# The image stage of an early-fusion block: new instruction orders, guard additions on ScalarE, Newton steps with PSUM operands, and no dummy products on TensorE

## The chip, the core and the metric

The kernel runs on one core of one Trainium2 chip. A core has five engines that run side by side, each with its own instruction queue in order: TensorE (matmul, rows PE; its weight loads PEld), VectorE (DVE), ScalarE (ACT), GpSimd (POOL) and SyncE (SP), which here only starts DMAs. They meet at semaphores. The metric is the device time of one execution in microseconds, as the median of the runs.

## What is computed

64 images of 3x224x224 are cut into 196 patches each, normalised and projected to 192 features; 128 text tokens are appended, so an image has 324 tokens. Then a selective scan (16 states per feature) and a mixture of experts (128 experts, the best 6 per token, plus a shared one) are added, each behind a layer norm.

```python
pn = (p - mu) * rsqrt(var + 1e-5) * ln_w + ln_b          # patches, 768 values each
h = concat([pn @ W + b + pos_emd, txt], axis=1)          # 64 x 324 x 192
x = layernorm(h)
B, C = split(x @ W_bc.T + b_bc)                          # 16 + 16
delta = softplus((x @ W_1.T + b_1) @ W_d.T + b_d)
state = exp(delta * A) * state + delta * B * x           # along the 324 tokens
h = h + sum(state * C)
x = layernorm(h)
sig = sigmoid(x @ Wg.T); choice = sig + e_bias           # best 6 of 128
w = 2.5 * sig[chosen] / (sum(sig[chosen]) + 1e-20)
out = h + shared(x) + sum(w * expert(x))                 # silu(x @ G) * (x @ U) @ D
```

## The kernel before

The program has a preparation, an **image stage** (`phase1`) and an expert stage (`phase2`). The change touches the image stage and, by a few instructions, the preparation.

The image stage works on pairs of images: 32 pairs, 648 tokens each. Its work on a pair is cut into pieces with a name and a number. The list `ORDER` gives each engine one fixed row of pieces, `(name, lag, number)`: in body i the engine does that piece for pair i - lag. So one body holds work on six pairs at once, from the embedding of a pair two ahead (lag -2) to the last products of a pair three behind (lag 3). `run_bodies` writes the first five bodies and the last six out and runs the others in a loop that holds two bodies, so an engine meets the loop's end once in two pairs. No scheduler moves anything: an engine takes its row as it stands and waits at semaphores.

The pieces that matter here:

- `emb_a`, `emb` (embedding products and sums), `emb_stats`, `emb_scale` (their normalisation), `ln1_*` and `ln2_*` (the layer norms), `x1_turn`, `x2_turn` (transposes), `bc_values`, `step`, `softplus` (what the scan needs).
- `decay` k on ScalarE (three Exp), `fill_b` k on GpSimd, `scan` k and `fill_c` k on VectorE, and the additions of `fill_c` on GpSimd, for the 16 states; `resid` adds the result.
- `gate`, `choose`, `weigh`, `count` (the choice of experts and running counts).
- `up_g` k, `up_u` k for k = 0 to 7: the shared expert. TensorE multiplies for `up_g`, ScalarE takes the Silu (`ag`), TensorE multiplies for `up_u`, VectorE multiplies both (`inter`). One pair of PSUM banks serves all of it, so the steps run in turn. `down_a`, `down` k are the products behind it and need all eight `inter`.
- `warm`: two products of the identity with a weight tile whose result nobody reads, eight times per pair.

ScalarE evaluates functions from table sets. `up_g` loads the set with Silu, `to_exp` the one with Exp and Ln; where an activation needs another set than the one loaded, the compiler puts a load ahead of it.

The inverse roots of the normalisations go by a guess and one Newton step: VectorE adds EPS to the variance (L706), ScalarE takes exp(-0.5 ln v) (L517, L519), VectorE does the step in `newton` (L651 to L653). The weights of the chosen experts go through L738 to L741: a sum, + 2e-20, a reciprocal, times 2.5. All of it lies in SBUF. The scans work in PSUM, in two regions `state_ps` of two banks each, of which 52 columns are unused.

Of the kernel before, what the change touches and what calls it, by code (L numbers as in the profile page):

```python
# [52 lines left out]
def wait(eng, sem, value):  # L53

    if not (isinstance(value, int) and value <= 0):
# [16 lines left out]
    "act": (
        ("decay", 0, 0), ("decay", 0, 1), ("down", 3, 0), ("decay", 0, 2), ("emb_a", -2, 0), ("resid", 1, 0), ("down", 3, 1), ("decay", 0, 3),
        ("emb_stats", -1, 0), ("decay", 0, 4), ("resid", 1, 1), ("down", 3, 2), ("up_g", 2, 0), ("decay", 0, 5), ("resid", 1, 2), ("decay", 0, 6),
        ("to_exp", 2, 0), ("count", 2, 0), ("ln2_stats", 1, 0), ("up_g", 2, 1), ("count", 2, 1), ("to_exp", 2, 1), ("emb_a", -2, 1), ("emb", -2, 0),
        ("ln2_apply", 1, 0), ("decay", 0, 7), ("ln1_stats", -1, 0), ("up_g", 2, 2), ("to_exp", 2, 2), ("x2_turn", 1, 0), ("ln1_apply", -1, 0),
        ("decay", 0, 8), ("decay", 0, 9), ("x2_turn", 1, 1), ("up_g", 2, 3), ("x2_turn", 1, 2), ("emb", -2, 1), ("to_exp", 2, 3), ("decay", 0, 10),
        ("x1_turn", -1, 0), ("up_g", 2, 4), ("x1_turn", -1, 1), ("to_exp", 2, 4), ("x1_turn", -1, 2), ("decay", 0, 11), ("decay", 0, 12),
        ("bc_values", -1, 0), ("up_g", 2, 5), ("gate", 1, 0), ("decay", 0, 13), ("gate", 1, 1), ("to_exp", 2, 5), ("step", -1, 0), ("decay", 0, 14),
        ("decay", 0, 15), ("step", -1, 1), ("up_g", 2, 6), ("to_exp", 2, 6), ("step", -1, 2), ("softplus", -1, 0), ("up_g", 2, 7), ("to_exp", 2, 7)  # L80
    ),
    "dve": (
        ("choose", 2, 0), ("choose", 2, 1), ("choose", 2, 2), ("scan", 0, 0), ("fill_c", 0, 0), ("scan", 0, 1), ("fill_c", 0, 1), ("scan", 0, 2),
        ("weigh", 2, 0), ("fill_c", 0, 2), ("scan", 0, 3), ("scan", 0, 4), ("fill_c", 0, 3), ("weigh", 2, 1), ("fill_c", 0, 4), ("up_u", 2, 0),
        ("ln2_stats", 1, 0), ("scan", 0, 5), ("find_a", 2, 0), ("ln2_apply", 1, 0), ("emb_scale", -1, 0), ("fill_c", 0, 5), ("up_u", 2, 1),
        ("ln1_stats", -1, 0), ("find", 2, 0), ("scan", 0, 6), ("ln1_apply", -1, 0), ("fill_c", 0, 6), ("scan", 0, 7), ("fill_c", 0, 7), ("up_u", 2, 2),
        ("scan", 0, 8), ("fill_c", 0, 8), ("scan", 0, 9), ("up_u", 2, 3), ("fill_c", 0, 9), ("scan", 0, 10), ("fill_c", 0, 10), ("up_u", 2, 4),
        ("scan", 0, 11), ("fill_c", 0, 11), ("scan", 0, 12), ("fill_c", 0, 12), ("scan", 0, 13), ("fill_c", 0, 13), ("up_u", 2, 5), ("scan", 0, 14),
        ("fill_c", 0, 14), ("up_u", 2, 6), ("emb_stats", -2, 0), ("scan", 0, 15), ("fill_c", 0, 15), ("up_u", 2, 7)
    ),  # L90
# [1136 lines left out]
```

## Time and profile before

| | |
|---|---|
| median of 3 runs | 4213.53 us (4209.94 to 4214.15) |
| profiled execution | 4215.05 us, span 4213.1 us |
| TensorE busy | 3809.9 us (90%) |
| VectorE | 3271.8 us (78%) |
| GpSimd | 3019.3 us (72%) |
| ScalarE | 2639.2 us (63%) |

The image stage fills about the first 3,130 us of the span, the expert stage the rest. The shares are averages over both; in the image stage all engines but SyncE work side by side. In the views below a time is counted from the span's start, a group is one line of the program with one shape, and what stands in brackets behind a row is idle time of the engine just before it and what ended it. "issue" is idle time for which the profile shows no other engine.

### The profile page before, as it was taken

The numbers are of one execution on the slowest core, as the hardware profiler recorded it, in microseconds if no ns is written. First come the engines' busy times: TensorE is split into PE (matmuls) and PEld (weight loads), VectorE is DVE, ScalarE is ACT, GpSimd is POOL, SyncE is SP. The second block draws the span as 40 slices with busy tenths as digits, with TensorE's granted clock in tenths as the row PEclk, the third lists the DMA queues.
The fourth block names the chain that finished last, engine by engine and source line by source line (L and its number), as shares of the span: only waits on it lengthen the run. The fifth ranks groups of instructions, "written<-read, shape, count | busy, mean of one in ns | idle before, by whom it ended". The sixth has DMA issues, their size and how long they took to land. (4 is left out here: it accounts for less than half of the span.)

```text
span 4213.1 us, 74856 instructions
## 1 busy us (share of the span) xinstructions
PE 3809.9 (90%) x22114; PEld 2893.5 (69%) x22114; DVE 3271.8 (78%) x5523; ACT 2639.2 (63%) x4838; POOL 3019.3 (72%) x1609
## 2 busy tenths in 40 slices
PE   3469999999999999999999999998887999999998
PEld 2346666766666666666666666666556999999997
DVE  1788888888888888888888888888614777777774
ACT  1468888778888777888878788877641222222222
POOL 0887888887888888788788788888503666666665
PEclk8669999999999999999999999999998999999999
DMA  3333333333333333333333332332106888888886
GB/s 84 89 82 85 84 92 97 82 94 99 85 85 90 92 92 88 94 85 91 97 80 94 92 93 79 93 83 77 48 13 155 209 208 208 207 209 208 208 208 140
DMA packets 245582, 473.55 MB, mean 112 GB/s; under 512 B 41693, under 2 KB 164129, under 8 KB 245269
## 3 DMA queue, kind: packets, MB, share of 16 engines
q1 hardware_dynamic: 205840, 429.90, 38.0%
q0 software_dynamic: 36864, 37.98, 5.9%
q8 instruction: 157, 2.57, 0.3%
q10 hardware_dynamic: 2564, 1.82, 0.2%
q14 instruction: 157, 1.28, 0.1%
HBM read 404.99 MB, written 64.56 MB: 111 GB/s over the span
## 5 line engine op out<-in xcount | busy, mean ns | idle before, releaser
L508 POOL TENSOR_TENSOR y<-y,state 128x972 f32<-128x972 f32 x448 | 1015.0, 2266 | 340.2 <-DVE state L669 331.0
L487 POOL TENSOR_TENSOR state<-du,b_rows 128x972 f32<-128x972 f32 x512 | 1189.1, 2336 | 3.0
L663 DVE TENSOR_TENSOR_SCAN ps<-ps,state 128x972 f32<-128x972 f32 x512 | 1113.6, 2181 | 61.6 <-ACT ps L531 48.1
L531 ACT ACTIVATE ps<-delta,a_neg 128x324 f32<-128x324 f32 x1536 | 727.2, 521 | 320.2 <-DVE state L669 259.7
L669 DVE TENSOR_TENSOR state<-ps,c_rows 128x972 f32<-128x972 f32 x512 | 597.9, 1168 | 35.2 <-DVE ps L663 0.5
L1043 POOL DMA_INDIRECT out_rows<-yo,scatter_idx x256 | 369.5, 1443 | 298.0 <-DVE scatter_idx L1126 239.6
L783 PE MATMUL ps<-ws_d,inter 116*98 116x192 f32 (+1 forms) x3072 | 536.2, 328 | 17.7 <-issue 13.4
L783 PEld LDWEIGHTS ps<-ws_d,inter 116*98 116x98 f32 (+1 forms) x3072 | 498.4, 174 | 25.7 <-issue 18.8
L755 DVE TENSOR_TENSOR inter<-ag,ps 116x648 f32<-116x648 f32 x256 | 211.5, 826 | 314.2 <-PE ps L768 314.1
L765 PE MATMUL ps<-x2f,ws_u 128*116 128x324 f32 x1024 | 341.2, 456 | 51.3 <-ACT ag L639 49.3
L765 PE MATMUL ps<-x2f,ws_g 128*116 128x324 f32 x1024 | 335.8, 451 | 28.0 <-DVE inter L755 22.4
L1174 PE MATMUL e_ps<-w_down,e_inter 116*96 116x192 f32 x2048 | 354.2, 326 | 0.7 <-DVE yo L1124 0.7
L641 ACT ACT_TABLE_LOAD x256 | 328.4, 1283 | 7.3
L636 ACT ACT_TABLE_LOAD x256 | 328.4, 1283 | 4.4
L1105 DVE TENSOR_TENSOR e_inter<-e_ag,e_ps 116x384 f32<-116x384 f32 x256 | 141.9, 554 | 238.0 <-ACT e_ag L1069 234.9
L1034 POOL DMA_INDIRECT xg<-token_rows,gather_idx x256 | 248.9, 972 | 106.6 <-issue 86.0
L1174 PEld LDWEIGHTS e_ps<-w_down,e_inter 116*96 116x96 f32 x2048 | 322.8, 163 | 1.4 <-issue 1.3
L1064 ACT ACTIVATE tw<-logit 96x2 f32<-96x2 f32 x128 | 26.1, 204 | 432.5 <-DVE logit L1114 432.5
L851 PE MATMUL ps<-w_tok,x_in 128*98 128x194 f32 x1536 | 296.5, 344 | 0.0
L765 PEld LDWEIGHTS ps<-x2f,ws_u 128*116 128x116 f32 x1024 | 167.9, 181 | 155.5 <-ACT ag L639 91.8
L1069 ACT ACTIVATE e_ag<-e_ps 116x384 f32<-116x384 f32 x256 | 125.7, 491 | 222.7 <-PE e_ps L1166 213.3
L851 PEld LDWEIGHTS ps<-w_tok,x_in 128*98 128x98 f32 x1536 | 254.1, 173 | 3.2
(174 smaller groups left out, 7339.0 us busy)
## 6 DMA issues: line engine op xcount, KB each, us to landing
b_rows<-bc_rows SPq DMA_DIRECT2D x256, 324.0 KB, 5.0
c_rows<-bc_rows SPq DMA_DIRECT2D x256, 324.0 KB, 5.6
w_lo<-in_we_up SPq DMA_DIRECT2D x128, 348.0 KB
w_down<-in_we_down SPq DMA_DIRECT2D x128, 336.0 KB
x_in<-in_x SPq DMA_DIRECT2D x32, 1176.0 KB, 7.9
w_hi<-in_we_up SPq DMA_DIRECT2D x256, 116.0 KB
image_cnt<-running_counts SPq DMA_DIRECT2D x256, 81.0 KB
w_lo<-in_we_up SPq DMA_DIRECT2D x128, 116.0 KB
```

The lines of the kernel that those rows point to most:

```text
L487: nc.gpsimd.tensor_tensor(b.state[n % 4][:], b.du[t.p][:], row, ALU.mult).then_inc(input_ready, 1)
L508: nc.gpsimd.tensor_tensor(y, y, b.state[n % 4][:], ALU.add).then_inc(y_added, 1)
L531: ins = nc.scalar.activation(to[:, c * L:c * L + L], b.delta[t.p][:, c, :], ACT.Exp, scale=b.a_neg[:, c, k:k + 1])
L636: nc.scalar.preload_act_table_set(SILU_SET)
L641: nc.scalar.preload_act_table_set(EXP_SET)
L663: nc.vector.tensor_tensor_scan(s, s, b.state[k % 4][:].rearrange("p a t -> p (a t)"), 0.0, ALU.mult, ALU.add).then_inc(scan_done, 1)
L669: nc.vector.tensor_tensor(b.state[k % 4][:], state_ps[k % 2].rearrange("p (a t) -> p a t", a=3), row, ALU.mult).then_inc(c_used, 1)
L765: nc.tensor.matmul(gu_ps[:, q], weights[:, 0, cols], b.x2f[t.p][:, q, :], start=True, stop=False)
L783: mm = nc.tensor.matmul(sums[0:ROWS[k], D * q:D * q + D], b.inter[:, j, q, OFF[k]:OFF[k] + ROWS[k]], b.ws_d[:, j, :], start=(j == 0), stop ...
L851: mm = nc.tensor.matmul(sums[0:98, 196 * c:196 * c + D + 2], b.x_in[:, k, f, at], b.w_tok[:, f, :], start=(f == 0), stop=(f == PC - 1))
L1043: nc.gpsimd.indirect_dma_start(out, bass.IndirectOffsetOnAxis(ap=scatter_idx[t.p][:, q:q + 1], axis=0), yo[t.p][:, q, :], None, compute_op ...
L1174: mm = nc.tensor.matmul(down_ps[:, D * q:D * q + D], inter[t.p][:, f // 2, f % 2, HALF * q:HALF * q + HALF], w_down[t.q][:, f, :], start=( ...
```

## The change

Five things, all in the image stage:

- New rows in `ORDER` for all five engines. The bodies are cut at another place: the eighth `up_g` and `up_u`, the last four scans of a pair and softplus stand in the next body.
- The EPS of the two layer norms and the sum and product on the experts' weights move from VectorE to ScalarE, as Identity activations with a bias from a small tile. The weights' factor is now 1 / (sum/2.5 + 2e-20/2.5): a sum on VectorE, one activation (`den`), one reciprocal (`factor`).
- `newton` keeps its intermediate values in the unused columns of the scan's PSUM region whose scan VectorE has done and not yet read (`held`), and has one instruction more, or two for a layer norm, whose result goes to SBUF and PSUM both. `emb_stats` does the same with as many instructions as before.
- `warm` and `find`: the eight `warm` are left out; `find`, which is done once, stands elsewhere.
- Three new semaphores for the handovers, and two small constants filled in the preparation.

```diff
     "pe": (
-        ("down_a", 3, 0), ("down", 3, 0), ("resid", 1, 0), ("down_a", 3, 1), ("down", 3, 1), ("resid", 1, 1), ("down_a", 3, 2), ("down", 3, 2),
+        ("up_u", 3, 7), ("down_a", 3, 0), ("down", 3, 0), ("down_a", 3, 1), ("down", 3, 1), ("resid", 1, 0), ("up_g", 2, 0), ("resid", 1, 1),
...
     "act": (
-        ("decay", 0, 0), ("decay", 0, 1), ("down", 3, 0), ("decay", 0, 2), ("emb_a", -2, 0), ("resid", 1, 0), ("down", 3, 1), ("decay", 0, 3),
+        ("up_g", 3, 7), ("to_exp", 2, 0), ("softplus", 0, 0), ("down", 3, 0), ("emb_a", -2, 0), ("decay", 0, 0), ("emb_stats", -1, 0),
...
     "sp": (
-        ("load_b", 0, 1), ("load_x", -2, 0), ("store_out", 3, 0), ("store_out", 3, 1), ("load_c", 0, 1), ("load_b", 0, 2), ("store_out", 3, 2),
+        ("load_b", 0, 0), ("load_x", -2, 0), ("store_out", 3, 0), ("load_b", 0, 1), ("store_out", 3, 1), ("store_out", 3, 2), ("store_mid", 2, 0),
...
-        ("load_c", -1, 0)
+        ("load_txt", -1, 0), ("load_c", 0, 2), ("load_b", 0, 2), ("load_c", 0, 3), ("load_b", 0, 3), ("bc_values", -1, 0), ("load_c", -1, 0),
+        ("load_c", -1, 1)
...
+def held(piece):
+    before = [(kind, k) for kind, _, k in ORDER["dve"]]
+    before = before[:before.index(piece)]
+    open_scans = [k for kind, k in before if kind == "scan" and ("fill_c", k) not in before]
+    return open_scans[-1] % 2
...
+                    elif kind == "den":
+                        act.wait_ge(den_summed, t.v + 1)
+                        nc.scalar.activation(b.top8[:, :, 1], b.top8[:, :, 0], ACT.Identity, bias=b.small[:, 1:2], scale=1.0 / SCALE).then_inc(den_scaled, 1)
                     elif kind in ("ln1_stats", "ln2_stats"):
                         m = int(kind[2]) - 1
+                        act.wait_ge(ln_mean[m], t.v + 1)
+                        nc.scalar.activation(stat[:, m + 1, 4, :], b.mean_var[m][:, :, 1], ACT.Identity, bias=b.small[:, 0:1]).then_inc(ln_var[m], 1)
                         rsqrt_guess(m + 1, 128, 6, ln_var[m], ln_log[m], ln_r0[m], t)
...
-                link(nc.vector.tensor_tensor(s[:, 0, :], s[:, 5, :], s[:, 5, :], ALU.mult))
-                link(nc.vector.scalar_tensor_tensor(s[:, 1, :], s[:, 0, :], -0.5, s[:, 4, :], ALU.mult, ALU.mult))
-                link(nc.vector.scalar_tensor_tensor(s[:, 3, :], s[:, 1, :], 1.5, s[:, 5, :], ALU.add, ALU.mult))
-                return s[:, 3, :]
+                p = [spare[held(piece)][0:rows, 8 * q:8 * q + cols] for q in range(4)]
+                link(nc.vector.tensor_scalar(p[0], s[:, 5, :], -0.5, None, ALU.mult))
+                link(nc.vector.tensor_tensor(p[1], p[0], s[:, 5, :], ALU.mult))
+                link(nc.vector.tensor_tensor(p[2], p[1], s[:, 4, :], ALU.mult))
+                if to is None:
+                    nc.vector.scalar_tensor_tensor(s[:, 3, :], p[2], 1.5, s[:, 5, :], ALU.add, ALU.mult)
+                    to = p[3]
+                link(nc.vector.scalar_tensor_tensor(to, p[2], 1.5, s[:, 5, :], ALU.add, ALU.mult))
+                return to
...
-                        nc.vector.tensor_scalar(stat[:, m + 1, 4, :], b.mean_var[m][:, :, 1], EPS, None, ALU.add).then_inc(ln_var[m], 1)
...
-                            link(nc.vector.tensor_scalar(den, den, 2e-20, None, ALU.add))
-                            link(nc.vector.reciprocal(b.top8[:, :, 1], den))
-                            nc.vector.tensor_scalar(b.x2[:, :, :, D], b.top8[:, :, 1].rearrange("p (b k) -> p b k", b=2), SCALE, None, ALU.mult).then_inc(factor_ready, 1)
+                            nc.vector.tensor_reduce(den, b.ch[:], AX.X, ALU.add).then_inc(den_summed, 1)
+                    elif kind == "factor":
+                        dve.wait_ge(den_scaled, t.v + 1)
+                        nc.vector.reciprocal(b.x2[:, :, :, D], b.top8[:, :, 1].rearrange("p (b k) -> p b k", b=2)).then_inc(factor_ready, 1)
```

Three places show what the rows of `ORDER` do to the instructions. The first is ScalarE at the guess of the first layer norm. Before, it stands behind a `decay`, and `up_g` 2 (`ag`) follows:

```order
L531 ACTIVATE ps<-delta,a_neg 128x324 x3
L517 ACTIVATE stat<-stat 128x6
L519 ACTIVATE stat<-stat 128x6
L636 ACT_TABLE_LOAD
L638 REGISTER_ALU
L639 ACTIVATE ag<-ps 116x648
L641 ACT_TABLE_LOAD
```

ScalarE at the same work after:

```order
L658 ACT_TABLE_LOAD
L660 REGISTER_ALU
L661 ACTIVATE ag<-ps 116x648
L569 ACTIVATE stat<-mean_var,small 128x6
L533 ACT_TABLE_LOAD
L533 ACTIVATE stat<-stat 128x6
L535 ACT_TABLE_LOAD
L535 ACTIVATE stat<-stat 128x6
L56 REGISTER_ALU
L547 ACTIVATE ps<-delta,a_neg 128x324 x3
```

The guess now stands behind the Silu, with a guard ahead of it and a table load for each of its two functions.

The second place is TensorE around the second `count` (`upto`, `mask`), with the embedding products (`x_sq`, `w_tok`) and `up_g` 1 (`ws_g`). Before:

```order
L829 MATMUL ps<-upto,mask 128x128
L765 MATMUL ps<-x2f,ws_g 116x324 x2
L768 MATMUL ps<-x2f,ws_g 116x324 x2
L56 REGISTER_ALU
L829 MATMUL ps<-upto,mask 128x324 x4
L829 MATMUL ps<-upto,mask 128x226
L829 MATMUL ps<-upto,mask 128x128
L847 MATMUL ps<-ones,x_sq 98x2 x6
L851 MATMUL ps<-w_tok,x_in 98x194 x6
```

TensorE there after:

```order
L874 MATMUL ps<-ones,x_sq 98x2 x6
L878 MATMUL ps<-w_tok,x_in 98x194 x6
L56 REGISTER_ALU
L856 MATMUL ps<-upto,mask 128x324 x4
L856 MATMUL ps<-upto,mask 128x226
L856 MATMUL ps<-upto,mask 128x128
L792 MATMUL ps<-x2f,ws_g 116x324 x2
L795 MATMUL ps<-x2f,ws_g 116x324 x2
```

The second count now stands ahead of `up_g` 1.

The third is TensorE at the end of the `up` chain, from a dummy (L834, L835) ahead of the eighth `up_u` (`ws_u`) to the first `down` (`ws_d`). Before:

```order
L834 MATMUL ps<-w_tok,ident 128x324
L835 MATMUL ps<-w_tok,ident 128x162
L870 REGISTER_ALU
L765 MATMUL ps<-x2f,ws_u 116x324 x2
L768 MATMUL ps<-x2f,ws_u 116x324 x2
L56 REGISTER_ALU
L834 MATMUL ps<-w_tok,ident 128x324
L835 MATMUL ps<-w_tok,ident 128x162
L56 REGISTER_ALU
L780 REGISTER_ALU
L783 MATMUL ps<-ws_d,inter 98x192 x8
```

TensorE there after:

```order
L792 MATMUL ps<-x2f,ws_g 116x324 x2
L795 MATMUL ps<-x2f,ws_g 116x324 x2
L897 REGISTER_ALU
L792 MATMUL ps<-x2f,ws_u 116x324 x2
L795 MATMUL ps<-x2f,ws_u 116x324 x2
L56 REGISTER_ALU
L807 REGISTER_ALU
L810 MATMUL ps<-ws_d,inter 98x192 x8
```

Nothing stands between the products any more, where the two dummies stood.

## Rows read from the trace of the kernel before

**Rows 1.** Busy time by stage: start:end, length, engines' busy us (instructions), clock, DMA.

```profile
1000.00:1400.00 400.00, 377.49 (x2047) 272.29 (x2048) 347.69 (x485) 316.86 (x543) 330.63 (x150) 0.99 0.34 92
```

**Rows 2.** ScalarE in order of time, three pairs: start us, length us, instruction.

```profile
1502.92 0.53 ACT L569 ACTIVATE cnt<-ps,run 128x324 f32<-128x324 f32 x1
...
1553.80 1.28 ACT L636 ACT_TABLE_LOAD   x1
1555.09 0.71 ACT L639 ACTIVATE ag<-ps 116x648 f32<-116x648 f32 x1
...
1592.23 0.53 ACT L569 ACTIVATE cnt<-ps,run 128x324 f32<-128x324 f32 x1
...
1643.08 1.28 ACT L636 ACT_TABLE_LOAD   x1
...
1685.91 0.53 ACT L569 ACTIVATE cnt<-ps,run 128x324 f32<-128x324 f32 x1
```

**Rows 3.** TensorE, and one row of ScalarE, in order of time in stretch one.

```profile
1558.87 2.84 PE L783 MATMUL ps<-ws_d,inter 116*98 116x192 f32 x16
...
1564.81 0.81 PE L796 MATMUL ps<-h,ident 98*98 98x192 f32 x4
...
1568.72 0.49 PE L785 MATMUL ps<-h,ident 98*98 98x192 f32 x2
...
1588.16 1.30 PE L765 MATMUL ps<-x2f,ws_g 128*116 128x324 f32 x4
...
1590.13 0.88 PE L829 MATMUL ps<-upto,mask 98*128 98x324 bf16 x6
...
1565.01 0.49 ACT L553 ACTIVATE h<-ps 98x384 f32<-98x384 f32 x1 [3.41 <-PE ps L785]
```

**Rows 4.** VectorE, TensorE and ScalarE in order of time, at the loop's end.

```profile
1557.99 0.83 DVE L755 TENSOR_TENSOR inter<-ag,ps 116x648 f32<-116x648 f32 x1 [1.49 <-PE ps L768]
...
1650.24 3.10 DVE L718 SCALAR_TENSOR_TENSOR ch<-gt,e_bias 128x768 f32<-128x768 f32 x1 [2.14 <-issue]
...
1649.38 2.84 PE L783 MATMUL ps<-ws_d,inter 116*98 116x192 f32 x16 [1.14 <-issue]
...
1648.08 2.81 ACT L531 ACTIVATE ps<-delta,a_neg 128x324 f32<-128x324 f32 x6 [1.70 <-POOL delta L498]
```

**Rows 5.** VectorE's groups, 1000 to 2600 us: count, busy us, mean ns, idle before.

```profile
L741 DVE TENSOR_SCALAR x<-top 128x6 f32<-128x6 f32 x18 | 34.9, 1940 | 0.6
L706 DVE TENSOR_SCALAR stat<-mean_var 128x6 f32<-128x6 f32 x35 | 29.7, 848 | 1.2
...
L739 DVE TENSOR_SCALAR top<-top 128x6 f32<-128x6 f32 x18 | 27.7, 1540 | 0.6
...
L651 DVE TENSOR_TENSOR stat<-stat 128x6 f32<-128x6 f32 x34 | 5.1, 149 | 0.0
```

**Rows 6.** ScalarE's groups over the whole span.

```profile
L641 ACT ACT_TABLE_LOAD x256 | 328.4, 1283 | 7.3
...
L626 ACT ACTIVATE soft<-soft 128x972 f32<-128x972 f32 x32 | 32.4, 1013 | 3.7
...
L517 ACT ACTIVATE stat<-stat 128x6 f32<-128x6 f32 x64 | 13.3, 207 | 23.2 <-DVE stat L706 20.9
```

**Rows 7.** VectorE's groups in the expert stage, 3400 to 3800 us.

```profile
L1093 DVE TENSOR_TENSOR tk<-tk,e_ps 96x2 f32<-96x2 f32 x52 | 7.9, 152 | 1.8
```

**Rows 8.** TensorE's groups, 1000 to 2600 us: the dummies.

```profile
L834 PE MATMUL ps<-w_tok,ident 128*128 128x324 f32 x278 | 113.0, 488 | 15.3 <-ACT gt L634 12.4 <-ACT soft L619 2.9
...
L835 PE MATMUL ps<-w_tok,ident 128*128 128x162 f32 x278 | 60.9, 301 | 0.0
```

**Rows 9.** Busy time in 4 us (as in rows 1), and TensorE in order of time.

```profile
1664.50:1668.50 4.00, 4.00 (x17) 3.94 (x18) 3.97 (x4) 2.04 (x6) 3.47 (x2) 0.57 0.56 140
...
1664.43 1.19 PE L796 MATMUL ps<-h,ident 98*98 98x192 f32 x4 [1.80 <-ACT h L559]
...
1670.09 0.49 PE L785 MATMUL ps<-h,ident 128*128 128x192 f32 x2
```

More of the change, by code:

```diff
@@ L68 @@
-        ("x1_turn", -1, 2), ("up_u", 2, 4), ("bc_values", -1, 0), ("up_g", 2, 5), ("gate", 1, 0), ("warm", 2, 4), ("gate", 1, 1), ("step", -1, 0),
-        ("up_u", 2, 5), ("step", -1, 1), ("up_g", 2, 6), ("warm", 2, 5), ("step", -1, 2), ("up_u", 2, 6), ("warm", 2, 6), ("up_g", 2, 7), ("warm", 2, 7),
-        ("up_u", 2, 7), ("warm", 1, 0)
+        ("up_u", 3, 7), ("down_a", 3, 0), ("down", 3, 0), ("down_a", 3, 1), ("down", 3, 1), ("resid", 1, 0), ("up_g", 2, 0), ("resid", 1, 1),
+        ("down_a", 3, 2), ("count", 2, 0), ("down", 3, 2), ("up_u", 2, 0), ("resid", 1, 2), ("emb_a", -2, 0), ("count", 2, 1), ("up_g", 2, 1),
@@ new lines @@
+        ("emb", -2, 0), ("up_u", 2, 1), ("x2_turn", 1, 0), ("up_g", 2, 2), ("x2_turn", 1, 1), ("emb_a", -2, 1), ("up_u", 2, 2), ("emb", -2, 1),
+        ("up_g", 2, 3), ("x2_turn", 1, 2), ("up_u", 2, 3), ("x1_turn", -1, 0), ("up_g", 2, 4), ("x1_turn", -1, 1), ("x1_turn", -1, 2), ("up_u", 2, 4),
+        ("bc_values", -1, 0), ("up_g", 2, 5), ("gate", 1, 0), ("step", -1, 0), ("up_u", 2, 5), ("find", 2, 0), ("gate", 1, 1), ("up_g", 2, 6),
+        ("step", -1, 1), ("up_u", 2, 6), ("step", -1, 2), ("up_g", 2, 7)
@@ L77 @@
[L77 to L80, printed above, removed]
+        ("up_g", 3, 7), ("to_exp", 2, 0), ("softplus", 0, 0), ("down", 3, 0), ("emb_a", -2, 0), ("decay", 0, 0), ("emb_stats", -1, 0),
@@ new lines @@
+        ("decay", 0, 1), ("to_exp", 2, 1), ("to_exp", 3, 7), ("resid", 1, 0), ("down", 3, 1), ("decay", 0, 2), ("decay", 0, 3), ("den", 2, 0),
+        ("resid", 1, 1), ("up_g", 2, 0), ("decay", 0, 4), ("down", 3, 2), ("count", 2, 0), ("decay", 0, 5), ("to_exp", 2, 3), ("resid", 1, 2),
+        ("decay", 0, 6), ("count", 2, 1), ("ln2_stats", 1, 0), ("up_g", 2, 1), ("ln2_apply", 1, 0), ("to_exp", 2, 2), ("emb_a", -2, 1),
+        ("decay", 0, 7), ("x2_turn", 1, 0), ("emb", -2, 0), ("up_g", 2, 2), ("ln1_stats", -1, 0), ("decay", 0, 8), ("x2_turn", 1, 1),
@@ new lines @@
+        ("ln1_apply", -1, 0), ("decay", 0, 9), ("up_g", 2, 3), ("emb", -2, 1), ("x2_turn", 1, 2), ("decay", 0, 10), ("x1_turn", -1, 0),
+        ("up_g", 2, 4), ("x1_turn", -1, 1), ("to_exp", 2, 4), ("x1_turn", -1, 2), ("decay", 0, 11), ("decay", 0, 12), ("bc_values", -1, 0),
+        ("up_g", 2, 5), ("gate", 1, 0), ("to_exp", 2, 5), ("step", -1, 0), ("decay", 0, 13), ("decay", 0, 14), ("gate", 1, 1), ("up_g", 2, 6),
+        ("step", -1, 1), ("to_exp", 2, 6), ("decay", 0, 15), ("step", -1, 2)
@@ L81 @@
     ),
     "dve": (
[L83 to L86, printed above, removed]
@@ new lines @@
+        ("scan", 1, 15), ("fill_c", 1, 15), ("up_u", 3, 7), ("choose", 2, 0), ("choose", 2, 1), ("choose", 2, 2), ("weigh", 2, 0), ("scan", 0, 0),
+        ("scan", 0, 1), ("fill_c", 0, 0), ("fill_c", 0, 1), ("weigh", 2, 1), ("scan", 0, 2), ("factor", 2, 0), ("fill_c", 0, 2), ("scan", 0, 3),
+        ("fill_c", 0, 3), ("scan", 0, 4), ("up_u", 2, 0), ("fill_c", 0, 4), ("ln2_stats", 1, 0), ("scan", 0, 5), ("ln2_apply", 1, 0),
+        ("emb_scale", -1, 0), ("fill_c", 0, 5), ("up_u", 2, 1), ("scan", 0, 6), ("ln1_stats", -1, 0), ("fill_c", 0, 6), ("scan", 0, 7),
@@ L90 @@
+        ("ln1_apply", -1, 0), ("fill_c", 0, 7), ("up_u", 2, 2), ("scan", 0, 8), ("fill_c", 0, 8), ("scan", 0, 9), ("emb_stats", -2, 0),
+        ("up_u", 2, 3), ("fill_c", 0, 9), ("scan", 0, 10), ("fill_c", 0, 10), ("up_u", 2, 4), ("scan", 0, 11), ("fill_c", 0, 11), ("find_a", 2, 0),
+        ("find", 2, 0)
     ),
     "pool": (
-        ("fill_c", 0, 0), ("fill_b", 0, 0), ("fill_b", 0, 1), ("fill_b", 0, 2), ("fill_b", 0, 3), ("fill_c", 0, 1), ("fill_b", 0, 4), ("fill_c", 0, 2),
-        ("fill_b", 0, 5), ("fill_c", 0, 3), ("fill_b", 0, 6), ("fill_b", 0, 7), ("fill_c", 0, 4), ("fill_c", 0, 5), ("fill_b", 0, 8), ("fill_c", 0, 6),
@@ L97 @@
+        ("softplus", 0, 0), ("fill_b", 0, 0), ("fill_b", 0, 1), ("fill_b", 0, 2), ("fill_b", 0, 3), ("fill_c", 0, 0), ("fill_c", 0, 1),
+        ("fill_b", 0, 4), ("fill_b", 0, 5), ("fill_c", 0, 2), ("fill_b", 0, 6), ("fill_c", 0, 3), ("fill_c", 0, 4), ("fill_c", 0, 5),
+        ("fill_b", 0, 7), ("fill_b", 0, 8), ("fill_c", 0, 6), ("fill_b", 0, 9), ("fill_c", 0, 7)
     ),
     "sp": (
-        ("load_b", 0, 1), ("load_x", -2, 0), ("store_out", 3, 0), ("store_out", 3, 1), ("load_c", 0, 1), ("load_b", 0, 2), ("store_out", 3, 2),
@@ L217, in __init__ @@
         self.mask = sb("mask", [128, 6, E], BF16)
+        self.small = sb("small", [128, 2])
         self.top8 = sb("top8", [128, 6, 8])
@@ L364, in phase1 @@
     state_ps = [flat[:, 1024 * r:1024 * r + 3 * L] for r in range(2)]
+    spare = [flat[:, 1024 * r + 3 * L:1024 * r + 1024] for r in range(2)]
     gu_ps = ps[0:HC, 4:6, 0:L]
```

51 lines of the change are left out of this document (22 added, 29 removed).

## The prediction

> **What bounds the kernel now.** I read the table by stage first. In the image stage all five engines are busy at once, none to the end: of 400 us TensorE 377, VectorE 348, GpSimd 331, ScalarE 317 [rows 1]. The expert stage behind it isn't touched. So the question is the time from one pair to the next, and which engine's order sets it. I then followed ScalarE through three pairs in the view in order of time. I cut a pair at two of its instructions: the table load ahead of the eighth Silu (L636), and the copy of the second count (L569). From the load to the count, **stretch one**, the trace has 1553.80 to 1592.23 = 38.43 us and, for the next pair, 1643.08 to 1685.91 = 42.83 us. From the count to the next load, **stretch two**, it has 1502.92 to 1553.80 = 50.88 and 1592.23 to 1643.08 = 50.85 us [rows 2]. So a pair takes 89.3 or 93.7 us in turn, 91.5 in the mean. All of the difference lies in stretch one.
>
> Stretch one is TensorE's. Its `down` products start at 1558.87, 5.07 us after the load, and from there to the second count at 1590.13 it runs piece behind piece, 31.26 us [rows 3]. Stretch two is ScalarE's: it runs from the count to the load with hardly a pause. VectorE, which does most of the edited work, waits in both.
>
> The 4.4 us that every second pair adds stand at the end of the loop, which holds two pairs: VectorE sits 2.14 us idle by "issue" and its next instruction then takes 3.10 us beside GpSimd; TensorE loses 1.14 us there. ScalarE shows nothing, since it waits for GpSimd there anyway (1.70 us) [rows 4].
>
> **The change part by part.** The terms are per pair.
>
> *VectorE's guards.* Three additions and a product on tiny tiles go: L739 1.54 us, L741 1.94, and L706 twice at 0.85, together 5.18 us [rows 5]. That is long for six columns; L651 on the same columns takes 0.15, so most of it is waiting. In their place ScalarE gets three instructions like its other ones on such tiles, 0.21 us each [rows 6].
>
> *Newton steps with PSUM operands.* Five more instructions in all (two for each layer norm, one for the embedding). On SBUF such a step takes 0.149 us [rows 5]; with a PSUM operand the expert stage has one at 0.152 [rows 7]. With 0.03 to 0.05 between them I take 0.2 each: 1.0 us more. VectorE gets 5.18 - 1.0 = 4.2 us lighter. But neither stretch ends on VectorE in the new order: in stretch one TensorE needs from it only the eighth `inter`, and that is in the 5.07 us. I book these 4.2 us at nothing. TensorE's and ScalarE's queues cover them, and if the cover fails a rival below has the price.
>
> *The eight dummies* take 113.0 + 60.9 us of 1,600 us, so 9.9 us of TensorE per pair [rows 8]. Most fill waits. The last one ends just before `down` starts at 1558.87, when the eighth `inter` is ready too (its row starts at 1557.99 and takes 0.83) [rows 3, 4]. Four more stand where TensorE has to wait for a Silu or for `inter`. In stretch two ScalarE sets the pace, so I book the dummies at nothing as well. What they cover is the clock, a rival below.
>
> *TensorE's new order in stretch one.* `up_g` 1 moves behind the second count: 1588.16 to 1590.13, 1.97 us less. `resid` 0 no longer stands between the `down` pieces, so `down_a` 1 waits until ScalarE has emptied the bank: 1565.01 + 0.49 + 0.08, against 1564.81 when TensorE is free, 0.77 us more [rows 3]. The count itself takes 0.95 us with its handover. Stretch one: 5.07 + 31.26 - 1.97 + 0.77 + 0.95 = 36.1 us, for every pair, where before it was 38.4 and 42.8.
>
> *ScalarE's new order in stretch two.* It gains the Silu of `up_g` 1 (0.73), the two steps of the second layer norm's guess (0.47) and two guards (0.45). Softplus leaves it (-2.08). Table loads go from 12 to 14, because the new order gives `ln1_stats` no `to_exp`, so Ln and Exp each load a set, and the second `gate` loads one too: 2 x 1.28 = 2.57. The durations are those of the groups [rows 6], with 0.02 to 0.05 between instructions. Stretch two: 50.85 + 0.73 + 0.47 + 0.45 - 2.08 + 2.57 = 53.0 us.
>
> A load costs its 1.28 us and no more: L636 starts at 1553.80 and its Silu at 1555.09 [rows 2]. The Trainium skill (ScalarE: Activation LUTs, What ACT_TABLE_LOAD costs) counts a drain with each switch, some 2.66 us in all; by that estimate stretch two would be 2.8 us longer. The trace disagrees with it, by those two rows.
>
> *ScalarE's loop end.* In the new order it falls between the last `step` and the load, on the path. Its price isn't in the trace: 0 (hidden there) to 2.14 us (VectorE's idle time); I take TensorE's 1.14 as the nearest engine with a queue running, 0.6 per pair [rows 4]. VectorE's loop end now stands ahead of scan 12 and of the last three `up_u`; for the eighth it waits 1.49 us even now, so I book nothing. TensorE's stands ahead of the eighth `up_u`, where it waits for the Silu.
>
> *SP's queue.* `load_b` 0 now stands behind a `load_c` that waits for the previous pair's last `fill_c`. The first `fill_b` must wait for softplus on GpSimd anyway, and I take 0, with 0 to 1 us as bounds.
>
> **The sum:** 36.1 + 53.0 + 0.6 = 89.7, with 0.3 for the clock (a sixth of one fall, below) 90.0 us, against 91.5. Some 30 of the intervals between 32 pairs run so: 30 x 1.5 = 45 us. The profiled execution took 4215 us (span 4213.1), 1.5 above the median of the runs shown, so the median should come to 4213.5 - 45 = 4168 us.
>
> **The rivals.**
>
> *The clock falls without the dummies (slower).* In stretch two TensorE has short work in waits, and the dummies stood there. For it: at 1664.5 to 1668.5, after TensorE had waited 1.80 us for ScalarE, the granted clock is 0.57, so mostly the lower level (1.2 of 2.4 GHz). A `resid` and the `down` half behind it take 1664.43 to 1670.09 = 5.66 us there, and 1564.81 to 1568.72 = 3.91 at full clock: 1.75 us lost [rows 3, 9]. Against it: the shorter pair makes TensorE's other work denser, and with ScalarE dense in stretch two part of each loss hides. One such fall per pair on the path takes the gain away; two make a pair 90.0 + 3.5 = 93.5 us, and 4213 + 60 = 4273. It decides from about one per pair. The Trainium skill (TensorE: Matmul & The Clock Gate, Why this matters for your kernels) warns against idle gaps between bursts of matmuls for this reason.
>
> *VectorE was the path.* If stretch one hangs on VectorE's dense row of scans, the 4.2 us count in full: 87.3 us a pair, 4213 - 126 = 4087. For it: the whole 4.4 us of the loop's end arise on VectorE and pass into the pair. Against it: TensorE's row from 1558.87 to 1590.13 in the other pair.
>
> *The loop's end stays.* If the new order passes a loss of 4.4 us on every second pair too, now by ScalarE, a pair takes 89.1 + 2.2 = 91.3 and the kernel 4207: no change.
>
> *The drain of a table load.* By the skill's figure a pair takes 92.8 us and the kernel 4252; no row bears it out.
>
> **How the numbers follow.** Forecast 0.58; VectorE's gain in full 0.09; no change by the loop's end 0.12; clock 0.19; the drain 0.02. So faster by over 0.2% (about what a measurement of this kernel can tell from no change) 0.67, within it 0.12, slower 0.21. Errors of 0.7 us in either stretch and the bounds of the loop's end and of SP's queue (0 to 2 us per pair) give 88.3 to 91.7 us and 4117 to 4219 for the forecast itself. The range for all reaches toward VectorE's case below and into the clock's above, with nearly one and a half falls per pair: 4100 to 4240.
>
> **What would show it.** ScalarE's two stretches should read 36 and 53 us, the second without idle time, and some 640 table loads instead of 573. VectorE's rows of 1.5 to 1.9 us on six columns should be gone, and its share of the image stage lower by 4 us per pair. If stretch one is near 38 again, TensorE's order is not what bounds it. If the granted clock in the image stage is under 0.95, or the up products' mean is well over 0.45 us, the clock rival is on. If stretch two is shorter than 52, the bound I put on ScalarE is wrong.

## The result and the profile after

| | before | after |
|---|---|---|
| median of the runs shown | 4212.5 us | 4261.5 us (4260.56 to 4262.03) |
| profiled execution, span | 4215 us, 4213.1 | 4262.0 us, 4260.0 |
| granted clock, whole span | 0.967 | 0.932 |
| mean time between two pairs' second counts, 700 to 2700 us | 91.4 us | 93.9 us |
| table loads | 581 | 636 |

The ratio is 1.0117, with an interval of 1.0099 to 1.0134: the change made the kernel 1.2% slower, where 1.1% faster was forecast. The time lies above the range.

Busy time of the stretch shown in [rows 1], now in the kernel after:

```profile
1000.00:1400.00 400.00, 353.18 (x1829) 243.90 (x1826) 321.18 (x472) 328.56 (x560) 317.83 (x146) 0.94 0.33 87
```

VectorE's share fell (348 to 321 us of 400), TensorE's too, since the dummies are gone (377 to 353), and the granted clock from 0.99 to 0.94. Only ScalarE is fuller than before (317 to 329 us): the time went into waits. The next view has ScalarE in order of time. L658 is the load ahead of the eighth Silu and L591 the count, the instructions at which [rows 2] cut a pair:

```profile
1527.27 0.53 ACT L591 ACTIVATE cnt<-ps,run 128x324 f32<-128x324 f32 x1 [1.61 <-PE ps L856]
...
1579.52 1.28 ACT L658 ACT_TABLE_LOAD   x1
...
1590.72 0.49 ACT L575 ACTIVATE h<-ps 98x384 f32<-98x384 f32 x1 [5.83 <-PE ps L812]
1594.64 1.18 ACT L553 ACTIVATE x_sq<-x_in 128x1176 f32<-128x1176 f32 x1 [3.43 <-DMA x_in<-in_x]
...
1617.11 0.53 ACT L591 ACTIVATE cnt<-ps,run 128x324 f32<-128x324 f32 x1 [0.55 <-PE ps L856]
...
1671.59 0.53 ACT L640 ACTIVATE delta<-ps,bd 128x324 f32<-128x324 f32 x1 [1.74 <-PE ps L890]
...
1675.49 1.28 ACT L658 ACT_TABLE_LOAD   x1 [2.95 <-issue]
...
1690.39 0.49 ACT L575 ACTIVATE h<-ps 98x384 f32<-98x384 f32 x1 [9.52 <-PE ps L812]
...
1715.49 0.53 ACT L591 ACTIVATE cnt<-ps,run 128x324 f32<-128x324 f32 x1 [1.61 <-PE ps L856]
```

The first pair of a loop turn: stretch two 1527.27 to 1579.52 = 52.25 us, stretch one to 1617.11 = 37.59. The second: 58.38 and 40.00 us. Over the loop the two kinds of pair take 90.5 and 97.2 us (medians), 187.7 per turn; the forecast was 180. Four things in these rows were not there before. The load of `x_in` comes late (3.43 us). ScalarE's loop end stands open ahead of the load (2.95 us by "issue"). In the second pair ScalarE waits for TensorE in stretch two (1.74 us here; 0.77 and 0.86 us in most turns). And there its first evacuation of `down` (the copy of the product out of PSUM) waits 9.52 us instead of 5.83. TensorE's rows, with the busy time of the same places, show why (the granted clock is the last number but two):

```profile
1584.59 2.84 PE L810 MATMUL ps<-ws_d,inter 116*98 116x192 f32 x16 [0.93 <-DVE inter L782]
...
1677.55 2.51 PE L792 MATMUL ps<-x2f,ws_u 128*116 128x324 f32 x4 [2.19 <-ACT ag L661]
...
1682.35 4.75 PE L810 MATMUL ps<-ws_d,inter 116*98 116x192 f32 x16 [0.93 <-DVE inter L782]
```

```profile
1679.00:1689.00 10.00, 9.07 (x35) 6.86 (x35) 7.12 (x22) 1.84 (x2) 7.55 (x5) 0.64 0.71 208
1582.00:1592.00 10.00, 8.49 (x49) 7.10 (x48) 7.48 (x24) 3.34 (x4) 8.73 (x5) 1.00 0.84 231
```

The same sixteen products take 4.75 us at a granted clock of 0.64 and 2.84 at 1.00; TensorE had waited 2.19 us for the eighth Silu, behind ScalarE's loop end. SP's queue, in order of time (start, length, line; `x_in` is L468), shows the late load:

```profile
1564.87 18.54 SPq L457 DMA_DIRECT2D c_rows<-bc_rows  x4
1583.52 1.16 SPq L448 DMA_DIRECT2D b_rows<-bc_rows  x2
1584.96 0.39 SPq L468 DMA_DIRECT2D x_in<-in_x  x1
```

The kernel before issues it 3.6 us ahead of its load L636 (1553.80 in [rows 2]):

```profile
1550.23 0.41 SPq L452 DMA_DIRECT2D x_in<-in_x  x1
```

Now it goes out 5.4 us behind the table load, since `load_b` 0 and `load_x` stand behind a second `load_c` that waits until VectorE has done all sixteen `fill_c` of the pair.

### The profile page after: what moved, and what is told of

Same layout as the page of the kernel before. It is cut to its first block and busy times, and to the rows that moved or that the text cites. A ratio compares the mean times of both kernels' runs of the same rounds, so it can differ in the third digit from the quotient of the medians.

```text
span 4260.0 us, 72850 instructions
## 1 busy us (share of the span) xinstructions
PE 3701.4 (87%) x21090; PEld 2786.6 (65%) x21090; DVE 3116.5 (73%) x5557; ACT 2719.2 (64%) x4989; POOL 3009.4 (71%) x1609
## 5 line engine op out<-in xcount | busy, mean ns | idle before, releaser
L503 POOL TENSOR_TENSOR state<-du,b_rows 128x972 f32<-128x972 f32 x512 | 1160.7, 2286 | 31.6 <-DMA b_rows<-bc_rows 18.3
L810 PE MATMUL ps<-ws_d,inter 116*98 116x192 f32 (+1 forms) x3072 | 561.3, 338 | 49.5 <-DVE inter L782 30.4
L810 PEld LDWEIGHTS ps<-ws_d,inter 116*98 116x98 f32 (+1 forms) x3072 | 512.5, 180 | 86.8 <-DVE inter L782 42.9
L792 PE MATMUL ps<-x2f,ws_u 128*116 128x324 f32 x1024 | 384.3, 503 | 159.7 <-ACT ag L661 151.1
L792 PE MATMUL ps<-x2f,ws_g 128*116 128x324 f32 x1024 | 349.2, 465 | 52.4 <-DVE inter L782 52.1
L792 PEld LDWEIGHTS ps<-x2f,ws_u 128*116 128x116 f32 x1024 | 184.5, 197 | 288.7 <-ACT ag L661 200.4
L658 ACT ACT_TABLE_LOAD x256 | 328.4, 1283 | 40.1 <-issue 34.0
L878 PE MATMUL ps<-w_tok,x_in 128*98 128x194 f32 x1536 | 316.9, 361 | 0.0
L663 ACT ACT_TABLE_LOAD x225 | 288.7, 1283 | 4.2
L878 PEld LDWEIGHTS ps<-w_tok,x_in 128*98 128x98 f32 x1536 | 270.5, 184 | 7.4
L792 PEld LDWEIGHTS ps<-x2f,ws_g 128*116 128x116 f32 x1024 | 172.8, 185 | 154.0 <-DVE inter L782 92.4
```

Of the source, the lines that this page charges most:

```text
L503: nc.gpsimd.tensor_tensor(b.state[n % 4][:], b.du[t.p][:], row, ALU.mult).then_inc(input_ready, 1)
L658: nc.scalar.preload_act_table_set(SILU_SET)
L663: nc.scalar.preload_act_table_set(EXP_SET)
L792: nc.tensor.matmul(gu_ps[:, q], weights[:, 0, cols], b.x2f[t.p][:, q, :], start=True, stop=False)
L810: mm = nc.tensor.matmul(sums[0:ROWS[k], D * q:D * q + D], b.inter[:, j, q, OFF[k]:OFF[k] + ROWS[k]], b.ws_d[:, j, :], start=(j == 0), stop ...
L878: mm = nc.tensor.matmul(sums[0:98, 196 * c:196 * c + D + 2], b.x_in[:, k, f, at], b.w_tok[:, f, :], start=(f == 0), stop=(f == PC - 1))
```

## Experiments

Ratios are to the kernel before on the same chip, with their intervals; the medians of before there were 4209 to 4211 us. The runs were made on several chips. Differences between two runs are those of their medians; by their ratios they come out within 5 us of that.

### ScalarE's loop end and SP's queue

**e2_act_seam.**

```diff
 "act":
-("up_g", 3, 7), ("to_exp", 2, 0), ("softplus", 0, 0), ("down", 3, 0), ...
+("down", 3, 0), ...
-... ("decay", 0, 15), ("step", -1, 2)
+... ("decay", 0, 15), ("step", -1, 2), ("up_g", 2, 7), ("to_exp", 1, 0), ("softplus", -1, 0)
```

> The changed kernel, with the place where ScalarE's loop ends moved: the eighth Silu, a table load and softplus now end the body instead of beginning the next, so ScalarE's order of work is the same and only the loop's end moves, to the front of its first evacuation of down, where it waits 5.83 us for TensorE. Theory 1, the loop's end costs on the path: the 2.73 us of idle time ahead of the eighth Silu of every second pair go, and with them the 2.3 us that stretch one loses there to the lower clock (TensorE waits 4.4 us less before down): 4262 - 15 x 5.0 = 4187 us. If the clock falls there anyway, only the 2.73 us go: 4221 us. Theory 2, the loop's end is not the cause: another engine's loop end or the load of x_in ends the wait instead, 4255 to 4262 us.

**e3_x_early.**

```diff
 "sp":
-("load_b", 0, 0), ("load_x", -2, 0), ("store_out", 3, 0), ... ("load_c", -1, 0), ("load_c", -1, 1)
+("load_x", -2, 0), ("load_b", 0, 0), ("load_c", 0, 1), ("store_out", 3, 0), ... ("load_c", -1, 0)
```

> The changed kernel with SP's queue in another order: the load of x_in stands ahead of the second load of c_rows, which waits for VectorE's last fill_c, and that load of c_rows goes behind it. Theory 1, the late x_in is on the path: ScalarE waits 4 us for it in the first pair of each loop turn, and stretch one there follows it one for one (37.25 us with a wait of 3.09, 38.23 with 4.08, 38.72 with 4.57). The wait goes, stretch one falls to the 36.1 us that TensorE needs, 2.1 us per two pairs: 4262 - 32 = 4230 us. Theory 2, the clock and the loop's end are all: the wait goes but TensorE or the scans end stretch one at 38 us again: 4262 us.

**e5_seam_x** has both.

> Both moves together: ScalarE's loop end ahead of down (as in e2_act_seam) and x_in loaded ahead of the second c_rows (as in e3_x_early). Theory 1, the two losses are separate: the gains measured alone add, 4262 - 39 - 57 = 4166 us, or a little more since in e3 the second pair of a loop turn still had 2.75 us of loop end and up to 4.2 us of slow down behind it; with pairs of 52.2 + 36.3 us and about 1 us of clock in stretch two a pair is 89.5 and the kernel 4150. Theory 2, one hides behind the other, or the loop end of VectorE or TensorE becomes the late one: 4190 to 4204 us.

Measured: e2 4222.5 us (1.0031, 1.0019 to 1.0044), e3 4204.2 (0.9992, 0.9981 to 1.0004), both 4140.9 (0.9833, 0.9816 to 0.9849). So 39 and 57 us alone, and 121 together, more than the sum of 96. ScalarE's waits from 700 to 2700 us, first in e2, then in e3 (us in total, times, longest):

```profile
ACT x_sq L553 <- DMA x_in<-in_x: 79.7, 20, 5.3
```

```profile
ACT L657 <- issue: 30.4, 11, 2.9
```

Each alone leaves the other: in e2 the late `x_in` now stops ScalarE in 20 pairs (10 in the kernel after), in e3 the loop end stands in all 11 turns. With both gone (e5, ScalarE in order of time) nothing of it is left:

```profile
1114.50 0.53 ACT L590 ACTIVATE cnt<-ps,run 128x324 f32<-128x324 f32 x1 [1.62 <-PE ps L855]
...
1166.71 1.28 ACT L657 ACT_TABLE_LOAD   x1
...
1177.91 0.49 ACT L574 ACTIVATE h<-ps 98x384 f32<-98x384 f32 x1 [5.84 <-PE ps L811]
1178.30 1.18 ACT L552 ACTIVATE x_sq<-x_in 128x1176 f32<-128x1176 f32 x1
...
1203.02 0.53 ACT L590 ACTIVATE cnt<-ps,run 128x324 f32<-128x324 f32 x1 [1.05 <-PE ps L855]
...
1255.47 1.28 ACT L657 ACT_TABLE_LOAD   x1
...
1266.71 0.49 ACT L574 ACTIVATE h<-ps 98x384 f32<-98x384 f32 x1 [5.87 <-PE ps L811]
...
1291.82 0.53 ACT L590 ACTIVATE cnt<-ps,run 128x324 f32<-128x324 f32 x1 [1.62 <-PE ps L855]
```

The first pair has no wait for `x_in` any more (1178.30). In the second, ScalarE's loop ends between 1255.47 and 1266.71, and the wait for TensorE there is 5.87 us, where the pair without a loop end has 5.84. Stretch two is 52.21 and 52.45 us, stretch one 36.31 and 36.35, a pair 88.5 to 88.9. These two lines of the orders turn a loss of 1.2% into a gain of 1.7%, without any dummy.

### The dummies and the clock

**e4_before_no_dummies** takes the eight `warm` pieces out of the kernel before. **e1_dummies_back** puts them into the kernel after, next to the same pieces. **e6_three_dummies** puts in three, and **e12_seam_x_three_dummies** the same three into e5:

```diff
 e6, e12, "pe":
+("up_u", 3, 7), ("warm", 3, 0), ("down_a", 3, 0), ...
+... ("up_u", 2, 1), ("warm", 2, 1), ... ("up_g", 2, 7), ("warm", 2, 7)
```

> The kernel before, with its old orders and arithmetic, without the eight dummies per pair. Theory 1, the dummies hold the clock: the granted clock in the image stage falls from 0.99 to about 0.94 as in the changed kernel; one to two falls per pair on the path at 1.75 us each make it 4265 to 4317 us. Theory 2, the new orders are the cause of the lower clock: clock 0.98 or more here, and the time within 8 us of 4213.

> The changed kernel with the eight dummy products per pair put back, each next to the piece it stood next to before. In the changed kernel two pairs of the loop take 90.4 + 97.2 = 187.6 us, where the forecast was 180. Theory 1, the clock: without the dummies the granted clock falls, which costs some 1.8 us of the second pair's stretch two (waits of 0.77, 0.86 and 0.4 us for TensorE) and 2.3 us or more of its stretch one (40.5 against 38.2). With the dummies back these 4.1 us per two pairs go: 4262 - 15 x 4.1 = 4200 us, the clock in the image stage back to 0.99. Theory 2, the orders alone are slower (the loop's end on ScalarE, the late load of x_in): the clock is a follower, the dummies take 1 us of TensorE here and there in stretch two, and the time stays at 4262 or rises to 4280.

> The changed kernel with three of the eight dummies put back, in the waits where nobody waits for TensorE: after the second up_u, after the eighth up_g and after the eighth up_u. Theory 1: the eight together were 20 us slower than none because some of them made ScalarE wait in stretch two (2.4, 0.7 and 0.3 us per pair), while those at the end kept down at full clock; so these three alone bring stretch one of the second pair from 40.5 to 38 us and leave stretch two as it is: 4262 - 35 = 4227 us. Theory 2: a dummy costs where it stands, and the clock is no loss on the path: 4262 us or more.

> As e5_seam_x, with the three dummies of e6_three_dummies. In e5 the granted clock is still low in some 3 to 7 us of every stretch two and in none of stretch one. Theory 1, where ScalarE sets the pace a low clock costs nothing: 4141 within 8 us, with a higher mean clock. Theory 2, the low clock still costs something there: 15 to 40 us faster.

Measured: e4 4295.8 us (1.0214, 1.0197 to 1.0231); e1 4281.1 (1.0172, 1.0146 to 1.0198); e6 4250.1 (1.0097, 1.0079 to 1.0114); e12 4171.3 (0.9908, 0.9891 to 0.9924). In the old orders the dummies are worth 87 us: without them the clock of 1000 to 1400 us is 0.92 (0.99 with them), and the second gate and the steps come late (TensorE):

```profile
1286.00 1.44 PE L863 MATMUL ps<-bcv,wd 32*128 32x324 f32 x2 [1.49 <-ACT gt L634]
1287.37 2.51 PE L765 MATMUL ps<-x2f,ws_u 128*116 128x324 f32 x4
```

The four up products of L765 take 2.51 us where the kernel before has 1.35. In the new orders they raise the clock too, 0.94 to 0.97 in e1, and make stretch one shorter (36.6 and 37.8 us instead of 38.2 and 40.5), but ScalarE then waits for TensorE in stretch two, which reads 56.1 and 57.3 us instead of 52.3 and 56.8. Its waits in e1:

```profile
ACT ag L661 <- PE ps L795: 41.9, 22, 4.1
...
ACT delta L640 <- PE ps L890: 22.0, 42, 0.7
```

So e1 came out 20 us slower than the change without them. e6 gave 11 us of the 35 expected (8 by the ratios, whose intervals overlap, so it isn't clear of noise). e12 lost 30 us, where its two theories had no change or a gain. Part of the loss shows in TensorE's row:

```profile
1262.41 0.44 PE L861 MATMUL ps<-w_tok,ident 128*128 128x162 f32 x2
1264.94 1.69 PE L791 MATMUL ps<-x2f,ws_u 128*116 128x324 f32 x4 [2.10 <-issue]
```

TensorE's loop end stands ahead of the eighth up product. In e5 nothing of it shows, since TensorE waits for the Silu there (1.51 us); with a dummy in that wait 2.10 us stand open. Between 700 and 2700 us this happens in 6 of the 11 turns, 13.1 us in all, and stretch one takes 39.3 to 39.6 us there; in the other 5 it takes 38.1 to 38.4, and the eighth product ahead of the Silu runs at a low clock (2.51 us instead of 1.35). e12 also answers what the low clock of e5 costs in stretch two. The same stretch, first in e12, then in e5:

```profile
1300.63:1352.63 52.00, 45.80 (x241) 27.80 (x242) 43.09 (x63) 51.10 (x91) 40.44 (x20) 1.00 0.43 112
1291.82:1343.80 51.98, 46.55 (x237) 28.55 (x238) 43.08 (x63) 51.08 (x90) 40.63 (x20) 0.97 0.43 112
```

At a clock of 1.00 it takes as long as at 0.97, since ScalarE is busy for 51.1 us of it: here the lower clock costs nothing.

### VectorE's guards

**e7_old_guards** is e5 with the additions of 2e-20 and EPS and the product with SCALE back on VectorE; **e9_guards_old_order** is the kernel before with those guards on ScalarE:

```diff
-nc.vector.tensor_scalar(stat[...], b.mean_var[m][:, :, 1], EPS, None, ALU.add).then_inc(ln_var[m], 1)
+nc.scalar.activation(stat[...], b.mean_var[m][:, :, 1], ACT.Identity, bias=b.small[:, 0:1]).then_inc(ln_var[m], 1)
```

The addition of 2e-20 and the product with SCALE go by `den` and `factor`; in e7 all of it is the other way round.

> As e5_seam_x, with the guards done on VectorE again as in the kernel before (the additions of 2e-20 and EPS and the product with SCALE as four instructions of VectorE, none on ScalarE); the Newton steps and the orders stay those of the changed kernel. Theory 1, VectorE is off the path: ScalarE is two guards of 0.3 us lighter in stretch two, VectorE 4 us heavier per pair in waits: 0 to 18 us faster than e5_seam_x. Theory 2, VectorE is on the path: 4.2 us a pair, up to 126 us slower than e5_seam_x.

> The kernel before with one part of the change alone: the guards on ScalarE (den, and the two EPS additions), VectorE's four instructions for them gone; orders, dummies and Newton steps as before, with den ahead of the seventh decay and factor behind the first up_u. Theory 1, in the old orders VectorE is off the path, as the prediction booked it: ScalarE is 0.6 us heavier in stretch two, so 4211 to 4230 us. Theory 2, VectorE's 4.2 us per pair count in the old orders too (as they did in the new ones, where putting the guards back on VectorE cost 135 us): 4085 to 4110 us.

Measured: e7 4275.7 us (1.0127, 1.0083 to 1.0170; single runs 4242 to 4280), 135 more than e5; e9 4173.7 (0.9910, 0.9893 to 0.9926), 35 less than before, between its two theories. ScalarE's wait for VectorE from 700 to 2700 us in e7, and the same in e5:

```profile
ACT ps L546 <- DVE state L693: 112.5, 81, 2.9
```

```profile
ACT ps L546 <- DVE state L695: 5.1, 13, 0.6
```

VectorE's row of scans holds up the decays, and stretch one is 37.3 to 42.4 us instead of 36.3. So VectorE is on the path as soon as the guards are back; the clock falls with it (0.94 from 1000 to 1400 us, 0.97 in e5), so not all of the 135 us is VectorE's work. The kernel before has the same wait, all of it in stretch one, and it is ScalarE's longest there; in e9 it is 31 us shorter. First before, then e9:

```profile
ACT ps L531 <- DVE state L669: 160.4, 66, 5.6
ACT ps L536 <- DVE state L680: 129.0, 44, 5.9
```

In the old orders stretch one takes 37.8 and 41.1 us in e9 where it took 38.4 and 42.8; under a third of the 4.2 us per pair comes through, and the 3.3 us that every second pair adds at the loop's end stay.

### Is stretch two ScalarE's?

**e8_fewer_loads** is e5 with `to_exp` ahead of `ln1_stats` and the Silu set loaded ahead of the second gate; **e10_two_loads_fewer** is e8 without the seventh Silu's own load; **e11_one_load_more** is e5 with one load of the set that is there already.

```diff
 e8, e10
+... ("to_exp", -1, 0), ("ln1_stats", -1, 0), ...
+... ("to_silu", 1, 1), ("gate", 1, 1), ("up_g", 2, 6)
 e10, at up_g
-nc.scalar.preload_act_table_set(SILU_SET)
+if k != 6:
+    nc.scalar.preload_act_table_set(SILU_SET)
 e11
+... ("decay", 0, 11), ("to_exp", 0, 0), ("decay", 0, 12), ...
```

> As e5_seam_x, with two table loads per pair less on ScalarE in stretch two: one to_exp ahead of the first layer norm's guess (one load for Ln and Exp instead of two), and the Silu set loaded ahead of the second gate (its Tanh is in that set, so the gate's own load goes). Theory 1, stretch two is ScalarE's and a load costs its 1.28 us: 2 x 1.28 = 2.57 us per pair less, 77 us faster than e5_seam_x. Theory 2, ScalarE is not what ends stretch two, or TensorE's turns and gates come late there at once: less than 25 us faster.

> As e8_fewer_loads, which turned out to save one load per pair and not two (the seventh Silu loaded its set again behind the gate): now that load is left out as well, 12 loads per pair in stretch two and one. Theory 1, ScalarE still ends stretch two for part of it: each load less gives some of its 1.28 us, 4110 us. Theory 2, after one load less TensorE's third and fourth up products end stretch two (ScalarE waited 0.88 us for them in e8): the time stays at 4130 to 4141 us.

> As e5_seam_x, with one table load per pair more in ScalarE's stretch two (the set that is loaded already, ahead of the thirteenth decay): the suspected bound made longer by a known price. Theory 1, stretch two is ScalarE's: 1.28 us a pair in full, 4141 + 38 = 4179 us. Theory 2, another engine has the last word there: under 15 us more.

Measured: e8 4137.6 us (0.9833, 0.9809 to 0.9858), e10 4109.7 (0.9755, 0.9738 to 0.9771), e11 4219.7 (1.0026, 1.0016 to 1.0036). e8 saved one load per pair (612 in all, 636 in e5), not two, and gained 3 us, which its interval can't tell from none; e10 has 581 and gained 31, or 1.0 us a pair for 2.57; e11 lost 79, or 2.6 us a pair for 1.28. Less work on ScalarE soon meets TensorE, whose fourth and seventh up products it then waits for (e10). Part of the saving is lost in every second stretch one, which reads 38.0 us at a clock of 0.96 where e5 has 36.5:

```profile
ACT ag L661 <- PE ps L797: 29.5, 29, 1.4
```

More of it costs twice its price: TensorE's clock is low for longer (10 us of a typical stretch two, 3 to 7 in e5), and ScalarE then waits for the gate (e11):

```profile
ACT gt L654 <- PE ps L847: 23.7, 17, 1.7
```

So ScalarE sets stretch two in e5, but by no more than about 1 us; TensorE's products for the Silus are right behind. e10 is the fastest kernel of this study.

## Why the prediction was wrong, point by point

**The two stretches held.** Forecast 36.1 us for stretch one, measured 36.31 wherever nothing disturbs it (e5, e3). Stretch two: 53.0 forecast, 52.0 to 52.5 measured, likewise. Taking `resid` 0 from between the `down` pieces and `up_g` 1 from ahead of the second count did in sum what was reckoned; `down` starts 5.07 us after the load, as before.

**The step that failed first: SP's queue.** The prediction priced `load_b` 0 behind the `load_c` at 0 to 1 us and stopped there. `load_x` stands behind both, and its cost went unpriced. Stretch one of the first pair follows the wait one for one: 37.25 us with 3.09 us of wait, 38.23 with 4.08, 38.72 with 4.57, so always 34.15 us and the wait. The first 2.2 us of such a wait would be free, since TensorE needs 36.31 us. The rest is about 1.9 us per turn, and 57 us in all when the wait is taken away alone. The other pair gets shorter too: its stretch one takes 37.8 us most often in e3 (40.4 before the move) and its stretch two 55.1 (56.8). The prediction's own sign, a stretch one near 38, came true; it was not TensorE's order that was wrong, but this wait.

**ScalarE's loop end was mis-sized.** 1.14 us per turn was taken, with 0 to 2.14 as bounds; it measured 2.73 to 2.95. The bounds came from other engines. What follows from it was not in the term: TensorE waits, and `down` runs at a low clock. Taken away alone it gave 39 us.

**The clock rival, half right.** Its sign, its size (two falls per pair, 4273) and its sign in the profile (0.94, under the 0.95 named) came true. In the second pair of a turn ScalarE waits 1.6 us in stretch two (0.77 and 0.86) behind an up product at a low clock, and stretch one is 4.2 us over 36.31. This stretch one has a clock of 0.87 where the first pair's has 1.00:

```profile
1299.04:1339.52 40.48, 36.64 (x196) 30.72 (x197) 31.55 (x50) 25.48 (x42) 32.77 (x15) 0.87 0.38 105
1391.78:1430.04 38.26, 33.15 (x200) 28.09 (x197) 29.51 (x49) 25.63 (x42) 31.41 (x15) 1.00 0.40 111
```

Per turn the stretches split into 52.25 + 36.31 twice, 2.7 for the loop end, 1.9 for `x_in`, and 1.8 and 4.2 for the second pair's two stretches, 187.7 us. (The last four are differences of these same stretches, so the sum proves nothing; the experiments do.) So the clock makes up to 3.0 us a pair and the two new waits 2.3, and the rival's 4273 came near for a reason only half its own. For the cause was not mainly that the dummies were missing: with all of them back the kernel is slower, and e5 without them has a clock of 0.97 from 1000 to 1400 us and takes 4141 us. The falls that cost time hang on the new waits: with both waits gone, stretch one has a clock of 1.00 in most pairs. In the old orders the rival's reason holds (e4). How much the clock costs in the changed kernel by itself could not be had: no run raised it there without moving the work too. The Trainium skill (TensorE: Matmul & The Clock Gate, Why this matters for your kernels) warns against gaps between bursts of products. e4's 87 us agree in direction. e1 shows the other side: there the dummies raised the clock, and the kernel was 20 us slower, since ScalarE waits for what stands behind them.

**VectorE's saving at nothing: wrong as a reason.** From 700 to 2700 us its work fell by 4.4 us per pair (79.7 to 75.3). This saving is what lets the new orders win at all: with the guards back, e5 goes from 4141 to 4276 us, 4.5 us a pair and above the kernel before. In the old orders 1.2 us a pair count (e9). The sum took stretch one from TensorE alone and never laid VectorE's row of scans beside it, though the trace of the kernel before has ScalarE waiting 160.4 us for it. Stretch one came out near the 36.1 us only because the saving was made.

**Smaller terms.** A guard takes 0.30 us and not 0.21. The table loads came as forecast (636 for 640), though the kernel before has 581 and not 573; each takes 1.28 us, and the next activation starts 0.01 us behind it, so the drain rival is out. The Newton steps take 0.16 to 0.17 us each, near the 0.2 taken; no run undoes them alone. Part of the 5.18 us only moved: the mask and the weighing take 1.66 and 1.86 us where 1.33 and 1.18 stood, while the first instruction of `choose` got shorter (1.95 to 1.43). The mask ends 0.42 us after the GpSimd instruction that runs at its start, in both kernels, so it is GpSimd that it waits for. In the kernel after:

```profile
L569 ACT ACTIVATE stat<-mean_var,small 128x6 f32<-128x6 f32 x34 | 10.0, 296 | 2.0
```

```profile
L762 DVE SCALAR_TENSOR_TENSOR ch<-gt,mask 128x768 f32<-128x768 f32 x17 | 31.7, 1862 | 0.6
L756 DVE TENSOR_SCALAR mask<-ch 128x768 bf16<-128x768 f32 x17 | 28.2, 1660 | 0.6
```

## What to carry to other kernels

When an order moves a wait on a DMA queue, list everything that stands behind that wait in the queue, not only the next transfer. When a list is turned so that a loop ends elsewhere, put each engine's loop end where that engine waits for another one anyway: here it is 1 to 3 us, and the order of work stays the same. Before a saving is booked at nothing, look who waits for that engine now. In this kernel, where two engines hold each other within a microsecond, a delay cost twice its length (e11) and a saving gave less than half of it (e10), and a dummy was a delay to whoever waited behind it.

## What the runs showed of the hardware

A load of a set that is already there takes the full 1.28 us (e11: 668 loads, all at 1283 ns). The end of a loop stands open by "issue" for 2.7 to 2.95 us on ScalarE, and for 2.0 to 2.3 us on TensorE in e12 (1.14 in the kernel before). On ScalarE nothing of it is left where it falls into a wait of 5.87 us for TensorE (e5).

An addition on six columns waits for GpSimd to the end of its instruction, as in e7 (VectorE, then GpSimd):

```profile
1446.01 1.81 DVE L731 TENSOR_SCALAR stat<-mean_var 128x6 f32<-128x6 f32 x1
```

```profile
1443.29 4.50 POOL L502 TENSOR_TENSOR state<-du,b_rows 128x972 f32<-128x972 f32 x2
```

1446.01 + 1.81 = 1447.82, and GpSimd ends at 1447.79. The same addition takes 0.17 us at 1532.04, where GpSimd's instruction is about to end (1532.17). All 42 of these additions in e7 from 700 to 2700 us, and all 44 in the kernel before, end 0.03 or 0.04 us after the GpSimd instruction that runs at their start. The Trainium skill (SBUF — State Buffer, SBUF: two separate sides) states that VectorE and GpSimd share a pair of ports: for VectorE instructions in a two-port mode or with two SBUF inputs, whichever engine starts first holds the pair for its whole instruction and the other is blocked. The trace agrees for these additions; in which mode they run it doesn't show.
